# Last stage of a graph kernel: the U2 product of an older group ahead of the step, the U1 product between two pairs, root and normalisation a step later

## What was changed

Six edits, all in the last stage.

1. PE: the step becomes `rows(g-3)`, first pair, `hidden(g-1)`, second pair, `turn_acc(g)`. `tail_pair` makes one pair.
2. ACT: `deviation(g-4)` stands first in step g (it was `deviation(g-3)`, behind the ReLU), and the normalisation in step g is that of g-5 (it was g-4). The loop has a step more.
3. SP: in a load zh goes ahead of zrow, each with its wait; in step g the store is that of g-5 (it was g-3).
4. The results lie in `OF`, four buffers, in place of three of `O`; with them four semaphores of the stores.
5. DVE's order is unchanged; its `rows` writes to `OF` and waits for the store of g-4 (it was g-3).
6. POOL is unchanged.

```diff
--- before.py
+++ after.py
@@ -183,6 +183,7 @@
         XT = node_buf[:, 5120:6144].rearrange("p (n f) -> p n f", n=2)
         HT = nb_part(6144, 4, RW)
         zb_in = nb_part(0, 3, HID)
+        OF = nb_part(3072, 4, HID)
         zh_in = node_buf[:, 1536:3072].rearrange("p (n f) -> p n f", n=3)
         Hs = node_buf[:, 6144:7168].rearrange("p (n f) -> p n f", n=2)
         wts = st[:, :, :, :].rearrange("p a s f -> p (a s f)")
@@ -268,7 +269,7 @@
         fin_in, f_zb, f_hps, f_h, f_relu, f_ops, f_o, f_std_in, f_std, f_norm, f_y = (
             sems("fin_in", 3), sem("f_zb"), sem("f_hps"), sem("f_h"), sem("f_relu"), sem("f_ops"), sem("f_o"),
             sem("f_std_in"), sem("f_std"), sem("f_norm"), sem("f_y"))
-        out_stored = sems("out_stored", 3)
+        out_stored = sems("out_stored", 4)
 
         def column(v):
             return v.rearrange("(n a) -> n a", a=1)
@@ -581,28 +582,28 @@
                 def load(g):
                     n = tiles_of(g)
                     if g >= 3:
+                        sp.wait_ge(f_h, g - 2)
+                    sp.dma_start(zh_in[:, g % 3, 0:n * P], zh[:, g * GT * P:(g * GT + n) * P]).then_inc(fin_in[g % 3], 16)
+                    if g >= 3:
                         sp.wait_ge(f_o, g - 2)
                     sp.dma_start(zb_in[:, g % 3, 0:n], table_rows(zrow, g)).then_inc(fin_in[g % 3], 16)
-                    if g >= 3:
-                        sp.wait_ge(f_h, g - 2)
-                    sp.dma_start(zh_in[:, g % 3, 0:n * P], zh[:, g * GT * P:(g * GT + n) * P]).then_inc(fin_in[g % 3], 16)
 
                 def store(g):
                     sp.wait_ge(f_y, g + 1)
                     if g < NG - 1:
-                        sp.dma_start(out[g * GT * P:(g + 1) * GT * P, :].rearrange("(t p) f -> p t f", p=P), O[:, g % 3]).then_inc(out_stored[g % 3], 32)
+                        sp.dma_start(out[g * GT * P:(g + 1) * GT * P, :].rearrange("(t p) f -> p t f", p=P), OF[:, g % 4]).then_inc(out_stored[g % 4], 32)
                     else:
                         full = (NT - 1) * P
-                        sp.dma_start(out[full - P:full, :], O[:, g % 3, 0]).then_inc(out_stored[g % 3], 16)
-                        sp.dma_start(out[full:N_NODES, :], O[0:LAST_ROWS, g % 3, 1]).then_inc(out_stored[g % 3], 16)
-
-                for g in range(NG + 3):
+                        sp.dma_start(out[full - P:full, :], OF[:, g % 4, 0]).then_inc(out_stored[g % 4], 16)
+                        sp.dma_start(out[full:N_NODES, :], OF[0:LAST_ROWS, g % 4, 1]).then_inc(out_stored[g % 4], 16)
+
+                for g in range(NG + 5):
                     if g < NG:
                         load(g)
-                    if g >= 3:
-                        store(g - 3)
-                for n in range(3):
-                    sp.wait_ge(out_stored[n], 32 * (NG // 3 + (1 if n < NG % 3 else 0)))
+                    if g >= 5:
+                        store(g - 5)
+                for n in range(4):
+                    sp.wait_ge(out_stored[n], 32 * (NG // 4 + (1 if n < NG % 4 else 0)))
 
             gat_loads(0)
             node_loads(1)
@@ -1039,14 +1040,19 @@
                         mm = pe.matmul(bP[:, j * HID:(j + 1) * HID], Hs[:, g % 2, j * P:(j + 1) * P], U2s[:, :], start=True, stop=True)
                     mm.then_inc(f_ops, 1)
 
+                def tail_pair(q, k):
+                    if q < SPARE:
+                        u, i = NB + q // UQ, q % UQ
+                        select_pair(2, u, u % RING, u // RING, 2 * i + k)
+
                 tail_quad(2, 0)
                 for g in range(NG + 3):
-                    if g + 1 < SPARE:
-                        tail_quad(2, g + 1)
+                    if g >= 3:
+                        rows(g - 3)
+                    tail_pair(g + 1, 0)
                     if 1 <= g <= NG:
                         hidden(g - 1)
-                    if g >= 3:
-                        rows(g - 3)
+                    tail_pair(g + 1, 1)
                     if g < NG:
                         turn_acc(g)
 
@@ -1282,7 +1288,7 @@
                 def normalize(g):
                     act.wait_ge(f_norm, g + 1)
                     for j in range(tiles_of(g)):
-                        rows = O[:, g % 3, j, :]
+                        rows = OF[:, g % 4, j, :]
                         step = act.activation(rows, rows, ACT.Identity, bias=nmr[:, g % 2, j:j + 1], scale=rstd[:, g % 2, j:j + 1])
                     step.then_inc(f_y, 1)
 
@@ -1295,15 +1301,15 @@
                         act.wait_ge(f_hps, g - 1)
                     act.activation(XT[:, g % 2, 0:n], X_bank[g % 2][:, 0:n], ACT.Copy).then_inc(f_xt, 1)
 
-                for g in range(NG + 4):
+                for g in range(NG + 5):
+                    if 4 <= g <= NG + 3:
+                        deviation(g - 4)
                     if g + 2 < SPARE:
                         tail_quad(2, g + 2)
                     if 2 <= g <= NG + 1:
                         hidden(g - 2)
-                    if 3 <= g <= NG + 2:
-                        deviation(g - 3)
-                    if g >= 4:
-                        normalize(g - 4)
+                    if g >= 5:
+                        normalize(g - 5)
                     if g < NG:
                         turned(g)
 
@@ -1757,11 +1763,11 @@
                     vec.tensor_tensor(Hs[:, g % 2, 0:n], Y_bank[g % 2][:, 0:n], zh_in[:, g % 3, 0:n], ALU.add).then_inc(f_h, 1)
 
                 def rows(g):
-                    n, to = tiles_of(g), O[:, g % 3, 0:tiles_of(g)]
+                    n, to = tiles_of(g), OF[:, g % 4, 0:tiles_of(g)]
                     dve.wait_ge(f_ops, g + 1)
                     dve.wait_ge(f_zb, g + 1)
-                    if g >= 3:
-                        dve.wait_ge(out_stored[g % 3], 32 * (g // 3))
+                    if g >= 4:
+                        dve.wait_ge(out_stored[g % 4], 32 * (g // 4))
                     vec.tensor_tensor(to, bP[:, 0:n * HID].rearrange("p (t f) -> p t f", t=n), zb_in[:, g % 3, 0:n], ALU.add).then_inc(f_o, 1)
                     dve.wait_ge(f_o, g + 1)
                     for j in range(n):
```

## What the kernel has to compute

```python
agg = jax.ops.segment_max(msgs, edge_dst, num_segments=n)
agg = jnp.where(deg[:, None] > 0, agg, jnp.zeros((), dtype=z.dtype))
W1a, W1b = (W1[:H], W1[H:])
hidden = jax.nn.relu(z @ W1a + agg @ W1b + b1)
return hidden @ W2 + b2
...
x = _layernorm(x + _L1_gnn_ref(x, edge_weight, src, dst, ...), axis=-1)
```

## Baseline

| | us |
|---|---|
| median of 3 runs | 7074.42 (7073.78 to 7074.45) |
| the profiled execution, own time | 7065.35 |
| its span | 7063.5 |
| busy in the span: PE / DVE / ACT / POOL | 5096.5 / 4187.9 / 4697.2 / 4891.4 |

### Profiler output for the unedited kernel

One profiled execution on the slowest core, in us unless ns is written; L12 is line 12 of the kernel. 1 busy time (PEld: TensorE's weight loads), 2 busy tenths in 40 slices (PEclk: granted clock), 3 DMA queues, 4 the chain that ended last, 5 costly groups with the idle time before them and its releaser, 6 DMA issues.

```text
span 7063.5 us, 134597 instructions
## 1 busy us (share of the span) xinstructions
PE 5096.5 (72%) x25557; PEld 4645.8 (66%) x25557; DVE 4187.9 (59%) x11662; ACT 4697.2 (66%) x10616; POOL 4891.4 (69%) x5194
## 2 busy tenths in 40 slices
PE   3788888888888688888888888754555545555556
PEld 3788788888787588788878778644444444444444
DVE  3355555555555645556555555675666666666664
ACT  2677777777777677777777777764555555555565
POOL 1777777777776477777777777537777777777751
PEclk7555555555555755655555555667888888888887
DMA  6644444444443354444444444365666666666653
GB/s 135 160 118 115 122 115 122 114 119 118 117 118 95 96 145 123 114 122 115 122 115 118 119 115 120 78 193 155 164 176 163 175 168 169 174 164 176 163 136 98
DMA packets 845166, 943.70 MB, mean 134 GB/s; under 512 B 191851, under 2 KB 577534, under 8 KB 844286
## 3 DMA queue, kind: packets, MB, share of 16 engines
q1 hardware_dynamic: 680098, 596.90, 30.0%
q0 software_dynamic: 160512, 336.41, 19.7%
q10 hardware_dynamic: 3696, 0.73, 0.1%
HBM read 881.50 MB, written 52.86 MB: 132 GB/s over the span
## 4 chain that ended last, share of the span: by engine, by line
POOL 32%; PE 30%; issue 17%; DVE 9%; ACT 6%; DMA 3%; SPq 1%; DVEq 1%; ACTq 0%; POOLq 0%
POOL G L694 32%; PE bS L857 14%; PE bA L824 12%; DVE acc L1482 4%; ACT st L1114 2%; ACT S L1128 1%; DVE acc L1477 1%; ACT st L1118 1%; DMA xr<-d_drel 1%; PE bM L874 1%; DMA G<-ztable,idx 1%; PE bA L1031 1%; PE bP L1039 0%; DMA G<-table,idx 0%; PE bM L868 0%
## 5 line engine op out<-in xcount | busy, mean ns | idle before, releaser
L694 POOL DMA_INDIRECT G<-table,idx x3328 | 3146.5, 945 | 1049.1 <-issue 986.9
L857 PE MATMUL bS<-G,S 128*128 x11808 | 2589.2, 382 | 376.8 <-DVE acc L1482 324.0
L857 PEld LDWEIGHTS bS<-G,S 128*128 128x128 f32 x11808 | 2258.6, 272 | 548.2 <-issue 536.2
L1482 DVE TENSOR_TENSOR acc<-acc,bS 128x136 f32 (+1 forms) x5904 | 1718.4, 291 | 704.2 <-DVE acc L1482 120.8
L1128 ACT ACTIVATE S<-iota_row,nd 128x128 f32<-128x128 f32 x5904 | 1870.2, 388 | 397.8 <-PE bS L857 363.1
L824 PEld LDWEIGHTS bA<-adst,st 128*128 128x128 f32 x7872 | 1692.2, 319 | 470.3 <-issue 469.7
L824 PE MATMUL bA<-adst,st 128*128 x7872 | 1683.0, 340 | 360.2 <-ACT st L1118 313.2
L694 POOL DMA_INDIRECT G<-ztable,idx x1664 | 1570.3, 944 | 524.1 <-issue 500.5
L1132 ACT ACTIVATE S<-S,one_col 128x512 f32<-128x512 f32 x1476 | 1065.1, 722 | 47.9
L1477 DVE SCALAR_TENSOR_TENSOR acc<-bS,acc 128x132 f32 x984 | 289.5, 294 | 981.2 <-PE bS L857 874.1
L1114 ACT ACTIVATE st<-xr,neg_p 128x512 f32<-128x512 f32 x984 | 695.3, 707 | 75.0 <-DMA xr<-d_drel 68.6
(11 more groups left out here) (213 smaller groups left out, 2922.5 us busy)
## 6 DMA issues: line engine op xcount, KB each, us to landing
xr<-d_drel SPq DMA_DIRECT2D x984, 256.0 KB
xr<-d_ew SPq DMA_DIRECT2D x312, 256.0 KB
st<-d_neg SPq DMA_DIRECT2D x312, 256.0 KB
G<-table,idx POOLq DMA_INDIRECT x3328
G<-ztable,idx POOLq DMA_INDIRECT x1664
isend<-d_ew SPq DMA_DIRECT2D x104, 256.0 KB
isend<-d_neg SPq DMA_DIRECT2D x104, 256.0 KB
table<-G SPq DMA_DIRECT2D x48, 264.0 KB, 3.7
```

Source lines behind the costliest of these rows:

```text
L694: pool.indirect_dma_start(G[:, r, c, 0:width], None, from_table, bass.IndirectOffsetOnAxis(ap=idx[:, r, c:c + 1], axis=0)).then_inc(gather ...
L857: mm = pe.matmul(bS[k % 3][:, j * w:(j + 1) * w], S[:, i % 3, s, :], Gf[:, bass.ds(chunk_at[0][s], w)], start=True, stop=True)
L1482: step(vec.tensor_tensor(rows, rows, bank[:, j * w:j * w + cols], ALU.add))
```

## On the chip

New time over old: 0.9899, so faster.

The changed kernel takes 7002.8 us (median of 5 runs, 7001.1 to 7006.4) against 7074.45 us before (5 runs, 7073.8 to 7075.3): ratio 0.9899, 95% interval 0.9885 to 0.9914, 71.7 us less. The forecast was 7008 us in a range of 7000 to 7034.

The account below looks back on a forecast made before the run. Two rings of waits through PE's "U1, then U2" were taken to bound the last stage. The middle's gain of 64 us and the drain's 2 made 66, so 7074.4 - 66 = 7008 us, range 7000 to 7034.

Parts of the forecast that it names:

- two rings: Last stage: two loops of waits between engines, both through PE's U1 then U2, said to set the 8.00 us step.
- first ring: Last stage: loop from DVE's addition and statistics over ACT's root, normalisation and copy to PE's U1 and U2, 7.88 us.
- The step's new length: Last stage: 5.05 us a step after the change, from DVE's and ACT's lists of 4.9 us each.
- the bound of 4.9: Last stage: shortest step expected, 4.9 us, if all waits between engines were gone.
- The clock: PE in the last stage: upper level nearly always, 3.5 us of PE work a step; mean clock before 0.75.
- the first rival: PE stays at the lower clock, so its 6.4 us list sets the step: 7034 us in all, chance 0.14.
- the late-loads rival: SP's zrow loads land late and hold DVE's U1 addition: slower, 7095 us at 16 us landing time, chance 0.02.
- The split pairs: PE's order: U1 between the two pairs of selections was said to cost nothing.
- The collision of POOL and DVE: Rival: DVE's scales held by POOL's bias addition, about 1.0 us a hit: 7027 us, chance 0.10.
- The queueing rival: Engines still queue, ACT idling 1.5 us a step, step 6.4 to 6.5 us: about 7036 us, chance 0.07.
- Start and drain: Ends of the last stage: start of 23.0 us stays, drain goes from 15.7 to some 13.7 us.
- the store wait: Drain: a wait of 1.59 us for a store, said to go with the fourth output buffer.

Follow-up runs that it names:

- e1: The kernel before with PE's new order alone; ACT's order, loads, stores and three output buffers as before: 6997.4 us, ratio 0.9907.
- e2: The changed kernel with PE's old order (both pairs, U1, U2, turn), all else as changed: 7048.5 us, ratio 0.9980.
- e11: The changed kernel with ACT's old order (root behind the ReLU, normalisation of g-4), all else as changed: 7007.2 us, ratio 0.9915.
- e6: The changed kernel with DVE's statistics made for two of four tiles and used for all: one execution, 6997.69 us.
- e4: The kernel before with six more small PE products per step in groups 3 to 22, put where PE idles: 7056.4 us, ratio 0.9991.
- e9: The kernel before with six extra PE products per step and POOL's bias addition on 2 of 128 columns: one execution, 7042.52 us.
- e8: The changed kernel with zrow loaded ahead of zh again, the later stores kept: 6992.6 us, ratio 0.9894.
- e3: The changed kernel with U1 behind both pairs in place of between them: 6989.4 us, ratio 0.9896.

## Afterwards

### Why the prediction was right, and where it was off

- **The bound.** Right: two rings of nearly 8 us through "U1, then U2". That each needed its own edit was wrong. The step "The copy of the turned group still stands behind four normalisations ... So the first ring is cut too" put that on ACT's order; e1 shows that PE's order cuts both (68.4 of 75.3 us), e2 that ACT's order without it gives 16.9. What ACT's order adds on top of PE's, 8.2 us by e11, comes mostly by the first step and by DVE's register load, of which the prediction has nothing.
- **The step's new length.** Forecast 5.05 us, measured 4.77, below even the bound of 4.9 that was to hold with all waits gone. Two terms were off. DVE's list was put at 4.90 and is 4.79: I counted 0.70 from the U1 addition to the U2 addition, which in the changed kernel start 0.60 apart (6938.17 to 6938.77). ACT's was put at 4.9 and is 4.65 by e6. And the 0.15 us added because "two engines at 4.9 us that pass work to each other will not both be full" was not needed: ACT is 93% busy over the middle stretch, DVE goes from one piece of its list to the next. Together 5.4 us in 19 steps.
- **The clock.** Right: 1.00 in the middle stretch, as in the dense start of before, and so the first rival (7034 us) is out. PE's busy time is 72.2 us in 93, some 3.7 us a step, near the 3.5 assumed. That PE idled at the lower clock because of the ring is borne out by e4 and e9: the upper clock is worth some 1.3 us of before's step.
- **Costs put at nothing.** The loads, yes: e8, and the late-loads rival with them; zrow landed in 2.7 us (median) in the change. The split pairs, yes: e3. The later stores and the fourth buffer I counted only in the drain; e1, without them, has four waits of DVE for a load, 4.9 us in all from 6890 us to 6985 us, and e8 clears the order of the loads of these.
- **The collision of POOL and DVE.** It didn't come (DVE's scaling 160 to 165 ns in all 25 places), as the placing of POOL's addition in DVE's quad said. As a cost of before, 2.6 us in all was right (2.7 by the scalings' own times). What I didn't see is that it stood next in line: with the clock raised and the ring left (e4), 15 of 25 scalings are held and most steps are some 0.8 us longer than without (e9).
- **The queueing rival.** Out: ACT's ReLU waits for DVE four times, 5.0 us in all.
- **Start and drain.** The start was said to stay and lost 1.05 us (10.70 to 9.65 from the first U1 product to that of group 3). The last two steps took 7.4 in place of 8. The drain was put at 13.7 and is 11.56: besides the store wait, PE's U2 products no longer stand behind U1 there either. e11, with the four buffers and PE's order but ACT's old one, has 10.76, so ACT's order costs 0.8 us in the drain.
- **The sum.** 66 us forecast, 75.3 in the stage: 5.4 (steps) + 0.6 + 2.1 (drain) + 1.05 (start) = 9.2 us too little. The medians moved by 71.7. The 3.6 us between are within what varies ahead of the stage, 11 us in these two profiles. That the time lies in the range of 7000 to 7034 us is partly luck, for 7074.4 - 75.3 would be 6999. Nor do the 7002 us at the lower end of the likely values follow from 4.9 us a step: 19 x 4.9 + 8 makes 101, and with it 7005.

### What to carry to other kernels

Where no engine is full and every wait is short, walk once round the ring of waits and look for the engine that it passes through twice in one step: putting the older group's work first there, ahead of the work that waits for the newer one, takes both waits out at once. Once the ring was cut, the step here was the longest single list, 4.79 us, with nothing on top for passing work between engines (most of it goes through two buffers or more; no run tries fewer). A cost measured inside a ring (a clock, a held port) says little of what it costs outside: both went to nothing here when the ring did. And an order on one engine can shift an issue on another into a short instruction of a third: compare that instruction's time between kernels before giving a difference to the order itself.

### What was not expected of the hardware

- DVE's load of the four registers of a quad takes 342 ns (median) in the change and 766 ns in e11, with the same code and data; that alone made a step 0.42 us longer. It is slow where it begins 0.34 to 0.48 us after SP has begun to issue a load (41 of 43 places in all the traces of the stage, against 5 of 278 elsewhere). Why is open.
- Six products of 128 columns put into PE's idle time in each of 20 steps made the stage of the kernel before 11.4 us shorter (194.5 to 183.1), as the granted clock of the middle stretch went from 0.75 to 0.92; with the collision gone as well (e9) it was 171.3.
- A scaling of 4 numbers per partition on DVE, 0.16 us alone, took up to 1.19 us beside an addition on POOL in the kernel before, and ended 18 to 19 ns after it in all four places.
